# A graph-attention block in FP32 by parts: where the first residual sum is held, and the order of the passes around it

**Profile.** The page is one execution under the profiler, slowest core; times in us unless marked ns, Lnnn a source line. Parts: engine busy times, 40 slices in busy tenths (PEclk is TensorE's granted clock), DMA queues, the critical chain, the costliest instruction groups (busy, mean ns, idle before and its releaser), DMA issues.

```text
span 1708.2 us, 34859 instructions
## 1 busy us (share of the span) xinstructions
PE 1560.8 (91%) x10560; PEld 1407.6 (82%) x10560; DVE 1398.3 (82%) x3536; ACT 1218.4 (71%) x2100; POOL 1171.0 (69%) x1570
## 2 busy tenths in 40 slices
PE   3789999999999899999999999989999999999994
PEld 2688888888888888988888898879888888888883
DVE  4778887888888788878888888888888888888862
ACT  4667777877777677767776776767777776777753
POOL 2556776777676666666665665676878778777777
PEclk9899999999999999999999999999999999999997
DMA  6422224223321321121112112212121221212201
GB/s 206 130 93 81 87 76 136 88 75 105 114 79 50 114 85 50 51 99 51 51 65 85 50 51 99 75 50 75 63 99 63 75 75 63 99 63 80 83 26 50
DMA packets 72924, 137.13 MB, mean 80 GB/s; under 512 B 7200, under 2 KB 44960, under 8 KB 72736
## 3 DMA queue, kind: packets, MB, share of 16 engines
q1 hardware_dynamic: 72736, 134.90, 23.1%
HBM read 101.33 MB, written 33.55 MB: 79 GB/s over the span
## 4 chain that ended last, share of the span: by engine, by line
DVE 38%; PE 25%; issue 24%; POOL 6%; ACT 4%; DVEq 1%; DMA 1%; POOLq 0%; ACTq 0%; SPq 0%
PE ps_acc L791 9%; PE ps_hid L726 8%; DVE score L867 6%; DVE hid_lo L945 5%; PE ps_turn L740 5%; DVE h L924 5%; DVE h L929 4%; DVE dot_junk L853 4%; DVE dot_junk L856 3%; POOL h_b L461 3%; DVE y L900 3%; ACT hid_hi L639 2%; DVE stats L909 2%; PE ps_turn L803 2%; DVE mv L913 2%
## 5 line engine op out<-in xcount | busy, mean ns | idle before, releaser
L791 PE MATMUL ps_acc<-w_hi,hid_hi 128*128 128x256 f32 x1536 | 444.2, 289 | 17.5 <-DVE hid_lo L945 17.3
L791 PE MATMUL ps_acc<-w_lo,hid_hi 128*128 128x256 f32 x1536 | 435.7, 284 | 0.0
L791 PE MATMUL ps_acc<-w_hi,hid_lo 128*128 128x256 f32 x1536 | 434.4, 283 | 0.0
L632 ACT ACTIVATE hid<-ps_hid,b_col 128x512 f32<-128x512 f32 x384 | 263.5, 686 | 196.5 <-PE ps_hid L726 196.5
L726 PE MATMUL ps_hid<-ht_hi,w_hi 128*128 128x512 f32 x768 | 316.5, 412 | 0.0
L791 PEld LDWEIGHTS ps_acc<-w_hi,hid_hi 128*128 128x128 f32 x1536 | 291.1, 190 | 23.1 <-DVE hid_lo L945 23.0
L726 PE MATMUL ps_hid<-ht_hi,w_lo 128*128 128x512 f32 x768 | 305.8, 398 | 0.0
L726 PE MATMUL ps_hid<-ht_lo,w_hi 128*128 128x512 f32 x768 | 304.7, 397 | 0.0
L791 PEld LDWEIGHTS ps_acc<-w_hi,hid_lo 128*128 128x128 f32 x1536 | 293.4, 191 | 0.0
L791 PEld LDWEIGHTS ps_acc<-w_lo,hid_hi 128*128 128x128 f32 x1536 | 292.7, 191 | 0.0
L434 POOL TENSOR_TENSOR var<-mv,eps_t 128x2 f32<-128x2 f32 x224 | 69.5, 310 | 321.8 <-DVE mv L913 321.7
(11 more groups left out here) (63 smaller groups left out, 3583.7 us busy)
## 6 DMA issues: line engine op xcount, KB each, us to landing
adj_t<-in_adj SPq DMA_DIRECT2D x16, 1024.0 KB, 6.6
x_mid<-x_new SPq DMA_DIRECT2D x32, 512.0 KB, 3.0
no_edge<-masks SPq DMA_DIRECT2D x32, 512.0 KB, 4.1
x_t<-x_mid SPq DMA_DIRECT2D x32, 512.0 KB, 3.9
x_res<-x_mid SPq DMA_DIRECT2D x32, 512.0 KB, 4.9
x_t<-in_x SPq DMA_DIRECT2D x16, 512.0 KB, 6.2
masks<-no_edge SPq DMA_DIRECT2D x16, 512.0 KB, 2.8
x_res<-in_x SPq DMA_DIRECT2D x16, 512.0 KB, 7.0
```

Of the source, the lines that this page charges most:

```text
L632: nc.scalar.activation(hid[:, k % G_RING, :], ps_hid[k % F1_BANKS][:, :], ACT.Gelu, bias=b1_col[:, u.layer, k:k + 1]).then_inc(hid_set, st ...
L791: mm = nc.tensor.matmul(ps_acc[pair][:, half * D:(half + 1) * D], g[:, k, cols], w[:, k, :], start=(n == 0), stop=(n == len(terms) - 1))
```

**Timings so far.**

- median of 3 runs: 1710.56 us (1708.02 to 1710.89)
- profiled execution, time and span: 1709.94 us, span 1708.2 us
- TensorE matmul busy: 1560.8 us (91%)
- VectorE busy: 1398.3 us (82%)
- ScalarE busy: 1218.4 us (71%)
- GpSimd busy: 1171.0 us (69%)
- mean granted TensorE clock: 0.983 of full speed

**Task.**

```python
mask = adjacency + eye(n) > 0
x = node_features
for l in range(3):
    si, sj = x @ attn_w[l, :d], x @ attn_w[l, d:]
    scores = leaky(si[:, :, None] + sj[:, None, :] + attn_b[l], 0.2)
    attn = softmax(where(mask, scores, -inf))
    h = layernorm(x + attn @ x, g1[l], beta1[l])
    ff = gelu(h @ W1[l] + b1[l]) @ W2[l] + b2[l]
    x = layernorm(h + ff, g2[l], beta2[l])
return layernorm(node_features + x)
```

**Patch.** The sum y1 of pair one stays in an SBUF tile of two rows instead of four; the sum of pair two is written back into its own PSUM bank and read there by the moments and the affine, whose first pass also stays in that bank. The affine takes pair two before pair one. So the third feed tile waits for pair two's h, and the turning of pair one, still first, waits for all of h. The spread of s_j moves from hidden block 5 to block 6 (counted from 0). On VectorE the last score pass and the shift come after the moments of pair two. ScalarE makes all four leaky passes before the exponentials, with the second half of the third normalization between them. GpSimd's order changes around the reciprocal deviations, and the low parts of blocks 2 and 5 are used before that of block 7 in the feed.

```diff
@@ -137,7 +137,7 @@
         recip = sb("recip", [P, NT])
         pt_hi = sb("pt_hi", [P, NT, N], F32R)
         pt_lo = sb("pt_lo", [P, NT, N], F32R)
-        y1 = sb("y1", [P, NT, D])
+        y1 = sb("y1", [P, 2, D])
         stats1 = sb("stats1", [P, NT, 6])
         mv1 = sb("mv1", [P, NT, 2])
         var1 = sb("var1", [P, NT])
@@ -247,6 +247,15 @@
             both = adj_t[:, :, :].bitcast(F32).rearrange("p (s h) (g d) -> p s (h g) d", s=2, d=D)
             return both[:, u.parity]
 
+        def y1_row(t):
+            return y1[:, t, :] if t < 2 else ps_acc[1][:, (t - 2) * D:(t - 1) * D]
+
+        def y2_row(t):
+            return y2[:, t, :]
+
+        def x_first_row(u):
+            return lambda t: x_first(u)[:, t, :]
+
         def last(u):
             return u.layer == L - 1
 
@@ -448,6 +457,8 @@
                 offset_of(u.at, pair, mv2, rstd2, mr2, nmr2, rstd2_set)
 
             def scale3(u, pair):
+                if not u.first_of_layer():
+                    pool.wait_ge(normed3, at_last(u) - UNIT + steps(2 * pair + 2, NT))
                 rstd_of(at_last(u), pair, moments3, mv3, var3, rstd3, rstd3_set, 8)
                 offset_of(at_last(u), pair, mv3, rstd3, mr3, nmr3, rstd3_set)
 
@@ -456,16 +467,24 @@
                     pool.wait_ge(params_in[u.layer], 16 * N_PARAMS)
                 if u.has_before():
                     pool.wait_ge(y2_set, u.at)
+                pool.wait_ge(h_set, u.at + UNIT)
                 for t in range(NT):
-                    pool.wait_ge(h_set, u.at + steps(t + 1, NT))
                     tt(h_b2[:, t, :], h[:, t, :], b2_bc[:, u.layer, :], ALU.add).then_inc(h_b2_set, steps(1, NT))
 
             def affine2(u, pair):
+
+                scale_rows(u, pair)
+                shift_rows(u, pair)
+
+            def scale_rows(u, pair):
 
                 for t in (2 * pair, 2 * pair + 1):
                     pool.wait_ge(normed2, u.at + steps(t + 1, NT))
                     tt(x_new[:, t, :], x_new[:, t, :], g2_bc[:, u.layer, :], ALU.mult)\
                         .then_inc(scaled2, steps(1, NT))
+
+            def shift_rows(u, pair):
+
                 for t in (2 * pair, 2 * pair + 1):
                     pool.wait_ge(scaled2, u.at + steps(t + 1, NT))
                     tt(x_new[:, t, :], x_new[:, t, :], beta2_bc[:, u.layer, :], ALU.add)\
@@ -532,14 +551,16 @@
                     add_b2(u)
                 if old and last(old):
                     scale3(old, 1)
+                if v:
+                    rstd_of(v.at, 0, moments1, mv1, var1, rstd1, rstd1_set, 4)
                 if u:
                     hidden_lo(u, 1)
-                if v:
-                    rstd_of(v.at, 0, moments1, mv1, var1, rstd1, rstd1_set, 4)
                 if prev:
-                    affine2(prev, 0)
+                    scale_rows(prev, 0)
                 if v:
                     rstd_of(v.at, 1, moments1, mv1, var1, rstd1, rstd1_set, 4)
+                if prev:
+                    shift_rows(prev, 0)
                 if v and v.first_of_layer() and v.layer > 0:
                     weight_lo(2 * v.layer)
                 if prev and last(prev):
@@ -577,19 +598,20 @@
                 nc.scalar.activation(no_edge[:, :, :], adj_t[:, :, :], ACT.Relu, bias=BIG, scale=-BIG)\
                     .then_inc(masked, UNIT)
 
-            def exps(u, pair):
-
-
-                for t in (2 * pair, 2 * pair + 1):
+            def leaky(u):
+
+                for t in range(NT):
                     act.wait_ge(scored, u.at + steps(t + 1, NT))
                     nc.scalar.activation(score[:, t, :], score[:, t, :], ACT.Prelu, bias=s_i[:, t:t + 1],
                                          alpha=SLOPE).then_inc(leaked, steps(1, NT))
-                if pair == 0:
-                    act.wait_ge(shifted, u.at + UNIT)
-                    if u.has_before():
-                        act.wait_ge(turned, u.at)
-                        act.wait_ge(recip_set, u.at)
-                for t in (2 * pair, 2 * pair + 1):
+
+            def exps(u):
+
+                act.wait_ge(shifted, u.at + UNIT)
+                if u.has_before():
+                    act.wait_ge(turned, u.at)
+                    act.wait_ge(recip_set, u.at)
+                for t in range(NT):
 
                     act.wait_ge(leaked, u.at + steps(t + 1, NT))
                     nc.scalar.activation(prob[:, t, :], score[:, t, :], ACT.Exp, bias=shift[:, t:t + 1],
@@ -684,8 +706,8 @@
                         mask(w)
                     if prev and k in (3, 4):
                         normalize2(prev, k - 3)
-                    if u and old and last(old) and k in (2, 6):
-                        normalize3(old, k // 4)
+                    if u and old and last(old) and k == 2:
+                        normalize3(old, 0)
                 if u:
                     hidden_hi(u, FT - 1)
                 if v and v.is_first():
@@ -694,8 +716,11 @@
                     weight_hi(2 * v.layer)
                 if w:
                     split_x(w)
-                    for pair in range(NP):
-                        exps(w, pair)
+                    leaky(w)
+                if u and old and last(old):
+                    normalize3(old, 1)
+                if w:
+                    exps(w)
                 if w and w.is_first():
                     weight_hi(0)
                 if v:
@@ -774,12 +799,14 @@
                 pair, half = divmod(t, 2)
                 if t == 0 and u.first_of_layer():
                     pe.wait_ge(w_lo_set, 2 * u.layer + 2)
-                if half == 0 and next_unit:
-
-                    pe.wait_ge(y1_set, next_unit.at + steps(2 * pair + 2, NT))
+                if t == 0 and next_unit:
+
+                    pe.wait_ge(y1_set, next_unit.at + steps(2, NT))
+                if t == 2 and next_unit:
+                    pe.wait_ge(h_set, next_unit.at + steps(2, NT))
                 cols = slice(t * P, (t + 1) * P)
 
-                terms = [(g, w, k) for k in VEC_LO + list(POOL_LO)
+                terms = [(g, w, k) for k in VEC_LO[:-1] + list(POOL_LO) + VEC_LO[-1:]
                          for g, w in ((hid_hi, w2_hi), (hid_hi, w2_lo), (hid_lo, w2_hi))]
                 for n, (g, w, k) in enumerate(terms):
                     if t == 0 and n % 3 == 0:
@@ -795,7 +822,7 @@
 
             def turn_h(u, pair):
 
-                pe.wait_ge(h_set, u.at + steps(2 * pair + 2, NT))
+                pe.wait_ge(h_set, u.at + steps(4 - 2 * pair, NT))
 
                 pe.wait_ge(pt_lo_set, u.at + steps(pair + 3, NT))
                 for d in range(DT):
@@ -820,7 +847,7 @@
                     for t in range(NT):
                         if v and AGG_AFTER[t] == k:
                             aggregate(v, t)
-                    if w and k == 5:
+                    if w and k == 6:
                         spread_sj(w)
                 if u:
                     feed(u, 0, v)
@@ -897,16 +924,16 @@
                     dve.wait_ge(x_res_in, u.at + UNIT)
                 for half in range(2):
                     t = 2 * pair + half
-                    v_.scalar_tensor_tensor(out=y1[:, t, :], in0=ps_acc[pair][:, half * D:(half + 1) * D],
+                    v_.scalar_tensor_tensor(out=y1_row(t), in0=ps_acc[pair][:, half * D:(half + 1) * D],
                                             scalar=recip[:, t:t + 1], in1=x_res[:, t, :],
                                             op0=ALU.mult, op1=ALU.add).then_inc(y1_set, steps(1, NT))
 
-            def moments(at, pair, ready, y, stats, mv, signal):
+            def moments(at, pair, ready, row, stats, mv, signal):
 
                 for half in range(2):
                     t = 2 * pair + half
                     dve.wait_ge(ready, at + steps(t + 1, NT))
-                    v_.bn_stats(stats[:, t, :], y[:, t, :]).then_inc(signal, steps(1, 8))
+                    v_.bn_stats(stats[:, t, :], row(t)).then_inc(signal, steps(1, 8))
                 for half in range(2):
                     t = 2 * pair + half
                     dve.wait_ge(signal, at + steps(4 * pair + 1 + half, 8))
@@ -914,19 +941,22 @@
 
             def affine1(u, pair):
 
-                if pair == 0 and u.first_of_layer():
-                    dve.wait_ge(params_in[u.layer], 16 * N_PARAMS)
+                if pair == 1:
+                    if u.first_of_layer():
+                        dve.wait_ge(params_in[u.layer], 16 * N_PARAMS)
+                    if u.has_before():
+                        dve.wait_ge(h_turned, u.at)
+                        dve.wait_ge(h_b2_set, u.at)
                 dve.wait_ge(rstd1_set, u.at + steps(2 * pair + 2, 4))
-                if pair == 0 and u.has_before():
-                    dve.wait_ge(h_turned, u.at)
-                    dve.wait_ge(h_b2_set, u.at)
-                for t in (2 * pair, 2 * pair + 1):
-                    v_.scalar_tensor_tensor(out=h[:, t, :], in0=y1[:, t, :], scalar=mv1[:, t, 0:1],
```

(33 more changed lines are left out.)

**Outcome.** Run time stayed within half a per cent, down by 0.48%.

The kernel after took 1700.94 us (median of 5 runs, 1700.57 to 1702.43) against 1710.44 us for the kernel before: a ratio of 0.9952, with an interval of 0.994 to 0.9963. It is faster by 9.5 us, where 27 were forecast.

A forecast was written before the change was run, and what follows sets the result against it. VectorE was taken to set the pace at a slot's end; about 0.4 us a slot, 20 us in all, plus some 8 us from the third norm in the last layer, gave 1683 us, range 1652 to 1710.

The forecast's parts named there:

- this term: Third norm moved off ScalarE's gelu stretch: may give some 8 us in the last layer's slots.
- 20 us from the affine: End of each slot, VectorE: pair two's cheaper affine, less the third feed tile's wait, gains about 0.4 us a slot.
- 9.6 to 9.9 were forecast: Last feed's start, counted from the last score: 9.6 us by the feed path, 9.9 by pair one's affine.
- the case for slower: Pair one's affine fully contended (3.7 us) plus the third feed tile's wait: about 1735 us; slower had chance 0.16.
- the premise of the forecast: End of a slot: VectorE, not TensorE, sets the pace.
- this price: Both turnings, 1.3 us, counted after pair one's affine: 5.6 + 3.0 + 1.3 = 9.9 us.
- 0.6 us more to gain in a mean slot: Before the change, a mean slot was put some 0.6 us above 9.7, its wait for h being 1.1 against 0.52.
- my sum: Time from the last score to the last feed in the slot shown: 9.7 us before, 9.9 by pair one's affine after.

**Why the prediction was right about the direction and wrong about the size.**

**The main cause of the gain.** The third normalization's second half, moved on ScalarE from hidden block 6 to behind the leaky passes, gave all of the 9.5 us. The changed kernel without this move took 1712.3 us, slower than the kernel before (ratio 1.0016, 1.0007 to 1.0025), against 1700.9 with it. On the kernel before, the move and the leaky-first order that came with it took 1707.9 to 1689.7 us. In the last layer ScalarE had waited 1.26 us for GpSimd's offset in the middle of the gelu stretch, and VectorE then lacked the next high part; with the move on the kernel before, those slots fell from 35.07 to 33.78 us. I forecast some 8 us for it in the last layer's slots, as an aside. Within the change it gave 8.6 us there, so this term was about right. On the kernel before it gave 15.8 there; the difference fits VectorE's low part of block 6, which took 0.72 us in these slots there and 1.71 in the changed kernel. I had looked at a slot of a middle layer only and knew of neither.

**The main cause of the missing gain.** I forecast 20 us from the affine: pair two's passes saved by PSUM, less the wait of the third feed tile. Without the third norm's move the rest of the change lost 3 to 4 us instead. The step that failed is where I began to count: at the last score pass, as if all ahead of it stayed as it was. There, in each steady slot, VectorE's low part of block 6 grew from 0.71 to 1.58 us, because it met GpSimd's low part of block 5, which the change puts behind another GpSimd step. That took 0.87 us off the gain, and a steady slot went from 33.09 to 33.34. Over the kernel VectorE's low parts took 36.4 us more.

Behind that point the sum came out near, in part by luck. From the end of the last low part to the last feed tile it is 9.3 us (14.69 + 1.3 - 6.65: the turnings begin 14.69 us after the slot's reciprocal and take 1.3, the low part ends at 6.65); 9.6 to 9.9 were forecast, and it was 9.7 before. Pair two's four passes take 1.6 us beside GpSimd's work (1.75 forecast, 3.6 before), and pair one's 3.3 (3.0 forecast; the 3.7 of the case for slower did not come, and its 1735 us had no sum behind them). But the last score and the shift, which I left at 2.0 us, take 1.4, because the two shift passes now run between GpSimd's affine passes and take 0.16 us each, not 0.60 and 0.59. Without that, which I had not foreseen, the stretch would have taken about 9.9 us, no less than before.

**The spread of s_j.** I said that most of what moving it frees would turn into another wait, since VectorE limits TensorE. So it did: the waits for s_j fell by 26 us and those for h rose by 25. But the move was not free. It lets ScalarE, and through it GpSimd, start earlier in the slot, into another collision: with GpSimd's low part alone put back to its old place the kernel still took 1698.0 us, and VectorE's low part of block 4 took 1.38 us in place of 0.69. With the spread put back as well it took 1662.1 us, and a steady slot 32.50. So these two small moves together cost 39 us (the spread put back alone was not run); without them the rest of the change, the third norm's move included, gains 46 us on the kernel before. TensorE's 39 us of waiting for s_j were free: last-layer slots without a blocked low part took 33.20 us with that wait and 33.18 without. That VectorE's passes set the slot, the premise of the forecast, is shown by the same run: its two low parts got shorter by 0.98 us and the slot by 1.00. The list of TensorE's waits had named the wrong thing to remove.

**Turning both pairs behind the last h.** I counted this price (1.3 us for both) and it is real: with pair two's turning first, the changed kernel took 1690.6 us and a steady slot 33.07.

**PSUM as the way out of the contention.** I inferred it from two pairs of passes. The runs bear it out: with all sums in SBUF and the new order kept, the kernel took 1918.8 us, since pair two's passes again took about 0.9 us each, the rest slid beside a 2.5 us GpSimd pass, and TensorE's granted clock was 0.50 after a wait of 4.75 us. How the 218 us divide among these three is not shown. The Trainium skill, "SBUF — State Buffer", section "SBUF: two separate sides", says that a VectorE operation with two SBUF inputs and a GpSimd operation that reads SBUF hold the shared ports in turn, each for its whole instruction. The trace agrees: the blocked low part of block 6 in the changed kernel, and that of block 4 with GpSimd's low part put back, each ended 0.55 us after GpSimd's pass, a little less than the 0.69 us that it takes alone.

**The mean slot.** I took 0.6 us more to gain in a mean slot, from a mean wait of 1.1 us against 0.52 in the slot that I looked at. The excess was not spread evenly: steady slots nearly all wait about 0.52, the last layer's about 1.0, and the rest lies in some single slots, with waits of up to 7.2 us; in one of them pair two's last passes took 3.42 us for two. A mean over unlike slots gave a gain to slots that could not have it. For the slot that I looked at, my sum said 9.7 us before and 9.9 after: the whole forecast of 0.4 us a slot stood on this 0.6.

Left open: how much of the 6.5 us at the start is owed to which part. With the third norm's move and its leaky-first order alone, 4.3 us were gained there, where no third normalization runs yet.

**What to carry to other kernels.**

Where VectorE and GpSimd both work out of SBUF, a new order is to be checked pass against pass over the whole slot, not only in the stretch that is edited: a pass of GpSimd that is moved by 1 us, or starts earlier because something upstream became faster, can block a VectorE pass that nobody touched. Put GpSimd's passes beside VectorE passes that read PSUM: an affine pass took 0.48 us there, against 0.92 to 0.96 out of SBUF. And take the trace of each kind of slot before pricing: the gain of this change lay in the last layer's slots, which one slot of a middle layer could not show.

**What the runs showed of the hardware that was not expected.**

Two waits of TensorE stood beside different clocks. Around its wait of 0.57 us for s_j in a steady slot of the kernel before, the granted clock was 1.00 in every window from 970 to 984 us. With all sums in SBUF it had been idle for 4.75 us before the turnings; from 1095.2 to 1097.0 us the granted clock was 0.50 of full speed (the level of 1.2 GHz, not 2.4), 0.81 in the mean to 1100.7, and the eight matmuls of the turnings took 1.97 us where they take 1.09 in the changed kernel. The mean over that kernel was 0.927, against 0.986. No run varied the length of a wait by itself.
